# Turning all four units of a quarter in the next quarter, with the outputs one quarter later and keys and values side by side

### What does this kernel compute?

```python
B, L, H = 16, 512, 256          # 16 heads of 16
q = heads(x @ Wq)
def attention(q, k, v, bias):
    s = einsum('bhqd,bhkd->bhqk', q, k) / sqrt(16)
    if bias is not None: s = s + bias
    return einsum('bhqk,bhkd->bhqd', softmax(s), v)
out_short = attention(q, k_s, v_s, -abs(pos_k - pos_q) * (1 - decay_factor))
out_long  = attention(q, k_l, v_l, None)
out = (sigmoid(mix) * out_short + (1 - sigmoid(mix)) * out_long) @ Wo
x = layernorm(x + out)
# the second layer: a recurrence over the 16 batch entries
for xt in x:
    f, i = sigmoid(xt @ wf.T + c @ uf.T + bf), sigmoid(xt @ wi.T + c @ ui.T + bi)
    g = tanh(xt @ wc.T + c @ uc.T + bc)
    c = f * c + i * g
x = layernorm(x + tanh(x @ wo.T + c @ uo.T + bo))
```

### What was edited?

All four units of a quarter are turned in the next quarter, one behind the other, with the outputs of the quarter before that in front of them, right behind the scores. The keys follow the turns, and the values follow the keys. ScalarE copies units 1 and 3 out, VectorE units 0 and 2. Gate, state, projection and transpose tasks of the second layer move to other places of the lists, most of them by one quarter.

```diff
--- before.py
+++ after.py
@@ -42,57 +42,46 @@
 def plan():
 
 
-    first = {n: [] for n in range(-1, QUARTERS + 2)}
-    second = {n: [] for n in range(-1, QUARTERS + 2)}
-    first[-1] = [("q", (0, 0)), ("q", (0, 1)), ("k", 0)]
-    first[0] = [("v", (0, c)) for c in range(TC)] + [("k", 1)]
-    second[0] = [("q", (1, 0)), ("q", (1, 1))]
-    for n in range(1, QUARTERS - 1):
+    first = {n: [] for n in range(-1, LAST)}
+    second = {n: [] for n in range(-1, LAST)}
+    for g in range(len(GROUPS) - 3):
+        at = 8 * g + 10
+        a, b = GROUPS[g]
+        first[at + 2] += [("xt", g)]
+        first[at + 5] += [("st", a)]
+        first[at + 8] += [("st", b)]
+    first[60] += [("xt", 6)]
+    first[61] += [("st", 12)]
+    first[62] += [("st", 13)]
+    first[63] += [("xt", 7)]
+    first[64] += [("st", 14)]
+    first[-1] += [("q", (0, 0)), ("q", (0, 1)), ("k", 0)]
+    for n in range(QUARTERS - 1):
         first[n].append(("k", n + 1))
-    for g in range(len(GROUPS) - 3):
-        at = 8 * g + 9
-        a, b = GROUPS[g]
-        second[at] += [("wo", g)]
-        second[at + 2] += [("xo", g)]
-        second[at + 5] += [("st", a)]
-        second[at + 8] += [("st", b)]
-    second[58] += [("xt", 6)]
-    second[59] += [("xo", 6)]
-    second[60] += [("st", 12)]
-    second[61] += [("wo", 7)]
-    second[62] += [("st", 13), ("xt", 7)]
-    second[63] += [("xo", 7)]
-    second[64] += [("st", 14)]
+    second[0] += [("q", (1, 0)), ("q", (1, 1)), ("v", (0, 0)), ("v", (0, 1))]
+    second[1] += [("v", (0, 2)), ("v", (0, 3))]
     for n in range(1, QUARTERS):
         b, c = (n - 1) // 4 + 1, (n - 1) % 4
         if b < B:
             second[n].append(("v", (b, c)))
     for g in range(len(GROUPS) - 3):
-        second[8 * g + 10] += [("xt", g)]
-    for g in range(len(GROUPS) - 3):
-        at = 8 * g + 9
+        at = 8 * g + 10
         a, b = GROUPS[g]
-
+        second[at] += [("wo", g)]
         for i, (kind, t) in enumerate((("f", a), ("i", a), ("g", a), ("f", b), ("i", b), ("g", b))):
             second[at + 2 + i].append((kind, t))
-    for n in range(8, QUARTERS - 3, 8):
-        second[n + 1].sort(key=lambda task: task[0] == "wo")
-    second[57] += [("wo", 6)]
-    second[58] += [("f", 12)]
-    first[59] += [("i", 12)]
-    second[59] += [("g", 12)]
-    second[60] += [("f", 13)]
-    first[61] += [("i", 13)]
-    second[61] += [("g", 13)]
-    second[62] += [("f", 14)]
-    first[63] += [("i", 14)]
-    second[63] += [("g", 14)]
+        second[at + 3] += [("xo", g)]
+    second[58] += [("wo", 6)]
+    second[60] += [("f", 12), ("i", 12), ("g", 12)]
+    second[61] += [("xo", 6), ("f", 13), ("i", 13), ("g", 13)]
+    second[62] += [("wo", 7)]
+    second[63] += [("f", 14), ("i", 14), ("g", 14), ("xo", 7)]
     second[65] += [("wo", 8), ("xt", 8), ("f", 15), ("i", 15), ("g", 15), ("xo", 8), ("st", 15), ("share", 0)]
     return first, second
 
 
+LAST = QUARTERS + 2
 FIRST, SECOND = plan()
-LAST = QUARTERS + 2
 
 TASKS, BANKS, BEFORE, AFTER = [], {}, {}, {}
 
@@ -101,11 +90,8 @@
     used, order = [0] * WORK, []
     for n in range(-1, LAST):
         if 1 <= n <= QUARTERS:
-            order += [("turn", 4 * n - 2), ("turn", 4 * n - 1)]
-        order += FIRST[n]
-        if 0 <= n < QUARTERS:
-            order += [("turn", 4 * n), ("turn", 4 * n + 1)]
-        order += SECOND[n]
+            order += [("turn", 4 * (n - 1) + j) for j in range(4)]
+        order += FIRST[n] + SECOND[n]
     for i, task in enumerate(order):
         bank = i % WORK
         BANKS[task], BEFORE[task] = bank, used[bank]
@@ -323,8 +309,10 @@
                 split_x(1, k)
             for n in range(LAST):
                 b, quarter = n // 4, n % 4
-                if b and quarter == 1:
+                if b and quarter == 2 and b < B:
                     split_outputs(b - 1)
+                if n == LAST - 1:
+                    split_outputs(B - 1)
                 for kind, arg in SECOND[n - 1]:
                     if kind == "wo":
                         deviation(arg)
@@ -421,16 +409,17 @@
             split_xq(1)
 
             for n in range(LAST):
-                if 1 <= n <= QUARTERS:
-                    turn_out(4 * n - 2)
                 if n < QUARTERS:
                     exponent(4 * n)
                     exponent(4 * n + 1)
+                if 1 <= n <= QUARTERS:
+                    turn_out(4 * n - 3)
+                    turn_out(4 * n - 1)
+                if n < QUARTERS:
+                    exponent(4 * n + 2)
                 for task in FIRST[n]:
                     take(task)
                 if n < QUARTERS:
-                    exponent(4 * n + 2)
-                    turn_out(4 * n)
                     exponent(4 * n + 3)
                 if n in SPLIT_IN:
                     split_weight(SPLIT_IN[n])
@@ -589,27 +578,32 @@
                     find_least(4 * n)
                     find_least(4 * n + 1)
                 if 1 <= n <= QUARTERS:
-                    turn_out(4 * n - 1)
+                    turn_out(4 * n - 4)
                 if n < QUARTERS:
                     invert(4 * n)
+                if 1 <= n <= QUARTERS:
+                    turn_out(4 * n - 2)
+                if n < QUARTERS:
+                    invert(4 * n + 1)
                     find_least(4 * n + 2)
-                    invert(4 * n + 1)
-                for task in FIRST[n]:
-                    take(task)
-                if n < QUARTERS:
                     find_least(4 * n + 3)
-                    invert(4 * n + 2)
-                    turn_out(4 * n + 1)
-                    invert(4 * n + 3)
                 for kind, arg in SECOND[n - 1]:
                     if kind == "wo":
                         normalise_rows(arg)
+                if n > 4 and n % 4 == 1 and n < QUARTERS:
+                    take_outputs(n // 4 - 1)
+                if n < QUARTERS:
+                    invert(4 * n + 2)
+                for task in FIRST[n]:
+                    take(task)
+                if n < QUARTERS:
+                    invert(4 * n + 3)
                 if n in SPLIT_IN:
                     split_weight(SPLIT_IN[n])
                 if n in (3, 4, 5):
                     bias_and_state(n - 3)
-                if n and n % 4 == 0:
-                    take_outputs(n // 4 - 1)
+                if n == QUARTERS:
+                    take_outputs(B - 1)
                 for task in SECOND[n]:
                     take(task)
                     if task == ("wo", len(GROUPS) - 1):
@@ -747,8 +741,8 @@
                 if n % 4 == 0:
                     for c in range(TC):
                         emptied_after(pe, ("v", (b, c)))
-                    if b >= 2:
-                        pe.wait_ge(out_taken, b - 1)
+                    if b:
+                        pe.wait_ge(out_taken, b)
                 for c in range(TC):
                     for j in range(PAIRS):
                         rows = slice(PAIR * j, PAIR * j + PAIR)
@@ -762,16 +756,15 @@
             for n in range(LAST):
                 if n < QUARTERS:
                     score(n)
+                if 2 <= n <= QUARTERS:
+                    weigh(n - 2)
                 if 1 <= n <= QUARTERS:
-                    turn(4 * n - 2)
-                    turn(4 * n - 1)
+                    for j in range(4):
+                        turn(4 * (n - 1) + j)
                 for task in FIRST[n]:
                     work_on(task)
-                if 1 <= n <= QUARTERS:
+                if n == QUARTERS:
                     weigh(n - 1)
-                if n < QUARTERS:
-                    turn(4 * n)
-                    turn(4 * n + 1)
                 for task in SECOND[n]:
                     work_on(task)
```

More of the change, by code:

```diff
@@ L591, in _ @@
                 if 1 <= n <= QUARTERS:
-                    turn_out(4 * n - 1)
+                    turn_out(4 * n - 4)
                 if n < QUARTERS:
                     invert(4 * n)
+                if 1 <= n <= QUARTERS:
+                    turn_out(4 * n - 2)
+                if n < QUARTERS:
+                    invert(4 * n + 1)
                     find_least(4 * n + 2)
-                    invert(4 * n + 1)
+                    find_least(4 * n + 3)
+                for kind, arg in SECOND[n - 1]:
+                    if kind == "wo":
+                        normalise_rows(arg)
+                if n > 4 and n % 4 == 1 and n < QUARTERS:
+                    take_outputs(n // 4 - 1)
+                if n < QUARTERS:
+                    invert(4 * n + 2)
                 for task in FIRST[n]:
@@ L599, in _ @@
                 if n < QUARTERS:
-                    find_least(4 * n + 3)
-                    invert(4 * n + 2)
-                    turn_out(4 * n + 1)
                     invert(4 * n + 3)
-                for kind, arg in SECOND[n - 1]:
-                    if kind == "wo":
-                        normalise_rows(arg)
                 if n in SPLIT_IN:
```

### Where does the old version spend its time?

How to read it: one execution, slowest core, us unless ns; L and a number is a source line. 1 busy time by engine, 2 the same in 40 slices (tenths; PEclk the granted TensorE clock), 3 DMA queues, 4 the chain that set the end, 5 groups by cost and what they waited for, 6 DMA issues and landing times.

```text
span 607.8 us, 13712 instructions; the slowest of 8 cores (604.3 to 607.8 us)
## 1 busy us (share of the span) xinstructions
PE 560.9 (92%) x5164; PEld 417.0 (69%) x5164; DVE 402.3 (66%) x1046; ACT 330.2 (54%) x816; POOL 298.5 (49%) x429
## 2 busy tenths in 40 slices
PE   3898898999999999999999999999999999899860
PEld 2665566777777777777767777777767777777660
DVE  2668787766676657766677667766676667566525
ACT  3474566655566545665566555665555655546315
POOL 3446464644555454644555454744465454334204
PEclk9898999999999999999999999999999999999975
DMA  7800301010001001010101000010101000000002
GB/s 191 258 2 2 105 1 36 2 36 1 36 2 37 1 2 36 2 36 2 36 1 37 2 6 31 2 37 1 36 1 36 1 2 2 2 1 1 2 1 70
DMA packets 10468, 16.62 MB, mean 27 GB/s; under 512 B 1250, under 2 KB 4642, under 8 KB 10404
## 3 DMA queue, kind: packets, MB, share of 16 engines
q1 hardware_dynamic: 10404, 15.74, 8.5%
HBM read 14.69 MB, written 1.05 MB: 26 GB/s over the span
## 4 chain that ended last, share of the span: by engine, by line
PE 85%; DVE 7%; ACT 3%; issue 2%; DMA 2%; POOL 0%; SPq 0%; ACTq 0%; POOLq 0%; DVEq 0%
PE work L653 41%; PE work L739 21%; PE out_ps L756 11%; PE scores_ps L730 10%; ACT probs L405 2%; DMA raw<-in_wk 2%; PE work L706 1%; PE work L713 1%; DVE x L512 1%; PE work L691 1%; DVE vals L471 1%; DVE turned L567 1%; DVE stats L633 1%; DVE xo L620 0%; DVE bias_rows L533 0%
## 5 line engine op out<-in xcount | busy, mean ns | idle before, releaser
L295 POOL TENSOR_SCALAR probs<-probs,inverse,small 128x512 f32<-128x512 f32 x256 | 196.5, 772 | 243.8 <-DVE inverse L563 243.1
L739 PEld LDWEIGHTS work<-ident_sb,probs 128*128 128x128 f32 x1024 | 108.8, 141 | 65.9 <-issue 61.4
L739 PE MATMUL work<-ident_sb,probs 128*128 128x128 f32 x1024 | 144.2, 281 | 0.1
L410 ACT ACTIVATE turned<-work 128x512 f32<-128x512 f32 x128 | 76.6, 599 | 119.0 <-PE work L739 118.9
L567 DVE COPY turned<-work 128x512 f32<-128x512 f32 x128 | 87.9, 686 | 39.3 <-PE work L739 39.3
L556 DVE CUSTOM_DVE_ANT_0 probs<-scores_ps,dist_sb 128x512 f32<-128x512 f32 x128 | 85.3, 685 | 15.9 <-PE scores_ps L730 15.8
L405 ACT ACTIVATE probs<-probs,least 128x512 f32<-128x512 f32 x128 | 91.3, 715 | 2.5 <-DVE least L556 2.5
L559 DVE TENSOR_REDUCE least<-scores_ps 128x1 f32<-128x512 f32 x128 | 83.6, 674 | 12.6 <-PE scores_ps L730 12.6
L405 ACT ACTIVATE probs<-scores_ps,least 128x512 f32<-128x512 f32 x128 | 87.4, 688 | 7.0 <-DVE least L559 7.0
L390 ACT ACTIVATE gates<-work 64x256 f32<-64x256 f32 x48 | 18.2, 378 | 103.4 <-PE work L653 103.4
L730 PE MATMUL scores_ps<-keys,q_pairs 32*128 32x512 f32 x512 | 73.0, 640 | 0.7 <-ACT keys L385 0.7
(11 more groups left out here) (130 smaller groups left out, 798.4 us busy)
## 6 DMA issues: line engine op xcount, KB each, us to landing
x_in<-in_xT SPq DMA_DIRECT2D x16, 512.0 KB, 4.1
xq_in<-in_xq SPq DMA_DIRECT2D x2, 512.0 KB, 8.2
x<-in_x_own SPq DMA_DIRECT2D x1, 896.0 KB, 6.7
out<-xo SPq DMA_DIRECT2D x7, 128.0 KB, 1.7
x<-in_uc SPq DMA_DIRECT2D x1, 768.0 KB, 10.2
xo<-in_wx SPq DMA_DIRECT2D x1, 768.0 KB, 12.1
raw<-in_wk SPq DMA_DIRECT2D x1, 512.0 KB, 9.4
raw<-in_wv SPq DMA_DIRECT2D x1, 512.0 KB, 10.2
```

Source lines behind the costliest of these rows:

```text
L295: pool.tensor_scalar(probs[:, u % P_RING, :], probs[:, u % P_RING, :], inverse[:, u % 8:u % 8 + 1], share, ALU.mult, ALU.mult).then_inc(no ...
L410: act.activation(turned[:, u % T_RING, :, :].rearrange("p c n -> p (c n)"), bank_of(("turn", u)), ACT.Copy).then_inc(emptied[BANKS["turn", ...
L739: last = pe.transpose(dst[:, P * c:P * c + P], probs[:, u % P_RING, P * c:P * c + P], ident_sb[:, :])
```

### How long did it take before?

| what | value |
|---|---|
| time, median of 3 | 609.09 us (608.69 to 611.27) |
| the profiled execution, its time | 609.55 us |
| its span, slowest core | 607.8 us (all cores: 604.3 to 607.8) |
| TensorE matmuls busy | 560.9 us (92%) |
| VectorE busy | 402.3 us (66%) |
| ScalarE busy | 330.2 us (54%) |
| GpSimd busy | 298.5 us (49%) |
| chain that ended last | TensorE 85%, VectorE 7%, ScalarE 3% |

### What was predicted before the run?

The prediction took TensorE as the bound, 149.56 of 150 us busy between 300 and 450 us. From 609 us it took 19 for closed gaps, added 9 for the copy wait and 1 for the end: 600 us, 8 in 10 within 587 to 613.

### Faster or slower?

Slower: a run takes 1.7% more time than it did.

The changed kernel takes 620.03 us (median of 4, 619.31 to 620.29), the kernel before 609.61 us (median of 4): ratio 1.0166, 95% interval 1.0141 to 1.0191. It is 10.4 us slower. The profiled execution took 619.90 us, its slowest core 618.0 us.

A forecast was written before the change was run, and what follows sets the result against it.

The forecast's parts named there:

- the sign: Whole kernel: predicted faster, 600 us against 609; chances faster 0.66, same 0.12, slower 0.22.
- the wait for the first turn's copy: Turns on three banks: the fourth waits for VectorE's copy of the first, costing 0.14 us a quarter, 9 us.
- The step for the end: End of the kernel: one output task and two turns come later, costing 0 to 1 us more.
- The gaps: TensorE between tasks: two gaps should go with the new order, 0.29 us a quarter, 19 us in 64 quarters.
- The value gap: Values behind turns: taken to lose as much as keys behind turns, 0.09 us; should go with values behind keys.
- The key gap: From last key matmul to outputs: 0.43 us against 0.23 inside the task, 0.20 lost; should go with outputs behind scores.
- The wait for the bank: Fourth turn on three banks: turn, drain, handovers and copy take 1.42 us against 1.28 for three turns, 0.14 a quarter.
- The rival that the prediction named: Late copies make turns and keys wait 0.4 us each quarter, 26 us against 19, giving 616 us; slower had 0.22.
- ScalarE behind its exponents: Copy of the second turn: in the slower case ScalarE reaches it late, so turns and keys wait 0.4 us each quarter.
- The end: End of the kernel: one output task and two turns later, put at 0 to 1 us more.

### Why was the prediction wrong?

The prediction was 600 us, with 587 to 613 as its range; the measured time is 620.0 us, and the sign was wrong too.

**Main cause.** The change moved VectorE's gate operations and GpSimd's input split on to each other in two of every eight quarters. A VectorE operation with two SBUF inputs that took 0.42 us before takes 1.25 us while GpSimd's subtraction of two tensors runs. Behind it stand the two minima and then VectorE's copy of the first turn, which in quarter 23 begins 1.35 us behind the start of that turn instead of the 0.69 of most quarters, and with four turns in a row on three banks the fourth turn hangs on that copy. ScalarE is late with it: its copy of the second turn stands behind two exponents, which wait for the same minima, and begins at 2.28 us instead of 1.14 to 1.30, so that the task behind the fourth turn waits too. With GpSimd's split alone moved to another place the kernel took 610.6 us, 9.4 less. On core 4, 6.6 us of this come from quarters 16 to 55 and 0.8 from quarter 15, where the collision is gone by it; 3.2 come from quarters 2 to 11, where no gate operation stands yet, so that part is not the collision. In the kernel before, the same move changed nothing in quarters 16 to 55 (340.0 us both times; the weight splits of quarters 1 to 9 were moved in the same run).

**The step that failed** is the wait for the first turn's copy. The prediction put it at 0.14 us a quarter, 9 us in all, with a copy that starts as soon as the turn is done; the turns took 12.0 us more in 40 quarters, 0.30 a quarter, most of it because in two of eight quarters VectorE came late. The prediction looked for late copies in the order of VectorE's queue, the gates and the two minima; it took every operation at its length before, and so it never asked what would run on GpSimd at that moment. The step for the end failed too, see below.

**The gaps: right mechanism, size wrong.** The prediction said that with outputs behind the scores and values behind the keys a gap of 0.20 us between keys and outputs and one of 0.09 between turns and values would go, 0.29 us a quarter and 19 us in all. Measured on core 4 of the two traces, keys and values together gained 7.8 us in 40 quarters, 0.19 a quarter. The value gap was right (1.48 to 1.39 us). The key gap was read from one quarter, and the quarter wasn't typical: there the outputs followed the last key matmul after 0.43 us, in most quarters after 0.32, as here in the kernel before, core 5:

```profile
330.05 0.39 PE L653 MATMUL work<-x_l,wk_h 128*128 128x512 f32 x1
330.37 0.86 PE L756 MATMUL out_ps<-turned,vals 128*32 128x128 f32 x24
```

Against 0.23 inside a task the gap was 0.09, and it brought 0.06 (the keys went from 1.56 to 1.50 us). A second quarter would have shown it. Over 64 quarters the two gaps are worth 12 us, not 19.

**The wait for the bank: right in quiet quarters.** Those are quarters in which VectorE is on time. The prediction added up one turn, the handovers and the copy to 1.42 us from the first turn to the fourth, 0.14 us more than three turns take. On core 4 the copy starts 0.69 us and the fourth turn 1.44 us behind the start of the first. Four turns take 1.86 us, where two pairs took 0.85 + 0.89 to 0.92: 0.10 to 0.12 more. With this and 0.15 us of gaps less the quiet quarter gained 0.03 us: 8.45 us with one gate task against 8.48 before. What the row did cost beyond that it cost where VectorE was late. With the keys put between the two pairs of turns, and nothing else undone, the kernel took 609.2 us, just the time before; with GpSimd's splits moved as well 604.7 us.

**The rival that the prediction named had the right sign and too small a size.** It said: VectorE reaches the first turn late, 0.4 us a quarter, 616 us. VectorE was late, but not evenly: of eight quarters one (8k+7) had 1.06 us of extra turn time, the next (8k) 0.46, and most others little. The prediction also named ScalarE behind its exponents: that is what shows in quarters 8k+2, 0.28 us, where VectorE's copy comes in time (0.69 us) and ScalarE's only at 1.49. How much the row of four turns hangs on VectorE showed when the outputs were put back behind the keys, so that the turns began 1.01 us earlier: the kernel took 675.7 us in one execution.

**The end: much undersized.** The prediction put one output task and two turns that come later at 0 to 1 us. From quarter 56 to the end core 4 took 113.6 us instead of 108.6, and no experiment changed that by its moves (113.3 to 115.4 us in all that kept outputs and gate tasks where the change put them). In the last quarter with scores, quarter 63, the changed kernel's TensorE, with the first of its turns and what follows them:

```profile
569.79 2.10 PE L733 MATMUL work<-ident_sb,probs 128*128 128x128 f32 x16
573.86 0.31 PE L685 MATMUL work<-ident_sb,x 64*128 64x64 f32 x2 [1.98 <-DVE x L501]
574.10 0.33 PE L700 MATMUL work<-bias_rows,ones 128*64 128x256 f32 x1
```

The transposition of the second layer's normalised rows (573.86) comes in front of the gates now and waits 1.98 us for VectorE, which has its four units of this quarter to do first. From the scores of quarter 63 to the last projection TensorE takes 18.57 us where it took 12.97. The outputs of one more quarter (1.0), two more turns (0.9), one more gate task (1.5) and this wait (2.0) are most of the 5.6. Quarters 56 to 62 are 2.2 us shorter in return. From the last projection to the end the work is the same, but it takes 31.7 us where it took 30.2, and the granted TensorE clock differs. Here are the first 9.92 us of it, before and then after (columns: stretch, length, busy time and instructions of matmuls, weight loads, VectorE, ScalarE, GpSimd, granted clock, DMA share, GB/s):

```profile
575.25:585.17 9.92, 7.18 (x47) 6.88 (x48) 2.20 (x6) 1.03 (x3) 0.74 (x2) 0.83 0.01 2
586.28:596.20 9.92, 7.19 (x33) 6.70 (x34) 2.19 (x6) 0.66 (x2) 0.74 (x2) 0.50 0.01 2
```

After the change the clock stands at the lower of its two levels, 1.2 GHz, in the whole stretch, and 33 matmuls get done where it was 47. These are the other 1.6 us of the 5.0. No run varied the end alone, so this part is read from the traces and not shown by an experiment; why the clock stayed low longer is open.

**The sum as measured,** on equal footing, with GpSimd's input splits and the splits of the weights moved out of the way in both orders: 606.2 us for the new order (two executions) against 603.1 for the old. On core 4 quarters 16 to 55 are 2.8 us shorter, quarters 2 to 15 are 0.3 longer and the end is 4.7 longer. Without these moves the new order's quarters 2 to 15 were 3.0 us longer, for which the prediction had no term. So the part of the idea that the prediction argued for is real and small, and the end takes more than it gives.

### What carries over to other kernels?

A new order shifts every engine against every other. For each engine whose result the critical one will wait for, ask what its neighbours do at the new moment: list VectorE's operations with two SBUF inputs, and see whether GpSimd reads SBUF then. A miss by 0.07 us, as in the kernel before, is no reserve.

Measure a gap in several quarters, not in one, and take the commonest; where a pattern repeats every eight quarters, sum over eight.

When tasks run back to back over a small ring of banks, the wait for the first copy is short only as long as the copying engine is on time. Cutting the row with a task of another kind (here the keys), with VectorE on time in both, took 7.5 us off the turns in 40 quarters and gave back 4.4 in the values and 2.2 in front of the keys; with 0.5 gained in the keys, that is 1.4 us less in all: a row pays with gaps closed, and costs in waits.

### What did the runs show of the hardware?

A VectorE operation with two SBUF inputs (64x256) and GpSimd's subtraction of two SBUF tensors (128x512) do not run side by side. VectorE's, begun 0.3 us after GpSimd's, lasted until 0.28 us behind its end: 1.25 us instead of 0.42, in 12 of 12 cases; in the kernel with keys between the turns, where in quarter 23 it began 0.19 us after, it lasted 1.35 us. Next to it, VectorE's subtraction with one input in PSUM and one in SBUF kept its 0.29 us in the middle of GpSimd's.

It isn't the subtraction alone, and it goes both ways. In quarter 3 of the changed kernel, core 4, GpSimd scales probabilities and rounds an input, and VectorE splits a weight of 128x512 between the two:

```profile
46.05 0.77 POOL L281 TENSOR_SCALAR probs<-probs,inverse,small 128x512 f32<-128x512 f32 x1 [0.38 <-DVE inverse L552]
46.30 1.05 DVE L444 SCALAR_TENSOR_TENSOR uc_l<-x,uc_h 128x512 fp32r<-128x512 f32 x1 [0.36 <-ACT uc_h L357]
46.79 1.05 POOL L266 TENSOR_SCALAR x_h<-x_in 128x512 fp32r<-128x512 f32 x1
```

A weight split of this size takes 0.69 us with GpSimd idle (at 4.54 us); behind the scaling it takes 1.05. GpSimd's rounding, begun while VectorE's split runs, takes 1.05 us where it takes 0.62 just ahead of quarter 23. Beside GpSimd's short scalings of 128x128 the gate operations of quarters 8k+2 take 0.50 and 0.47 us instead of 0.42.

The Trainium skill, "SBUF — State Buffer", section "Who interferes with whom", states that "A DVE instruction with two SBUF inputs contends with a GpSimd instruction that reads SBUF", that this is an exclusive lock whose order of issue decides who is blocked, and that a VectorE instruction with at most one SBUF input stays clear of it outside certain modes. All three agree with this case's traces: 1.25 us against 0.42 with an end 0.28 us behind GpSimd's, GpSimd's 1.05 us against 0.62 where VectorE was first, and 0.29 us unchanged.
